# Weight products on transposed x first, channel mixing applied to their result

**Profiler page.** The page is one execution under the profiler, slowest core; times in us unless marked ns, Lnnn a source line. Parts: engine busy times, 40 slices in busy tenths (PEclk is TensorE's granted clock), DMA queues, the critical chain, the costliest instruction groups (busy, mean ns, idle before and its releaser), DMA issues.

```text
span 1074.3 us, 16995 instructions
## 1 busy us (share of the span) xinstructions
PE 1043.5 (97%) x6289; PEld 1037.5 (97%) x6289; DVE 543.5 (51%) x1298; ACT 201.2 (19%) x404; POOL 206.8 (19%) x138
## 2 busy tenths in 40 slices
PE   2799999999999999999999999999999999999998
PEld 1799999999999999999999999999999999999998
DVE  5854554554554554554554554554554554554551
ACT  5311211211211211211211211211211211211210
POOL 4621211211211211211211211211211211211210
PEclk9999999999999999999999999999999999999999
DMA  6621221221221221221221221221221221221200
GB/s 189 235 86 46 83 85 45 83 85 45 83 85 45 83 85 45 83 85 45 83 85 45 83 85 45 83 83 48 83 85 46 82 85 46 82 85 46 83 40 40
DMA packets 41836, 82.43 MB, mean 77 GB/s; under 512 B 13626, under 2 KB 24890, under 8 KB 41658
## 3 DMA queue, kind: packets, MB, share of 16 engines
q1 hardware_dynamic: 41826, 82.30, 23.9%
HBM read 46.46 MB, written 35.68 MB: 76 GB/s over the span
## 4 chain that ended last, share of the span: by engine, by line
PE 96%; DVE 2%; issue 1%; DMA 1%; ACT 0%; SPq 0%; DVEq 0%
PE ps_main L337 25%; PE ps_main L336 25%; PE ps_main L338 25%; PE ps_main L345 8%; PE ps_y L329 6%; PE ps_y L328 6%; DMA mix_space<-in_mix_w 1%; PE ps_main L409 1%; DVE y_parts L235 0%; PE ps_main L350 0%; DVE y_parts L579 0%; DMA mix<-mix_space 0%; DVE y_sb L569 0%; DVE mix_parts L558 0%; DVE y_sb L565 0%
## 5 line engine op out<-in xcount | busy, mean ns | idle before, releaser
L336 PE MATMUL ps_main<-w_hi,y_parts 128*128 128x388 f32 (+1 forms) x1536 | 526.0, 342 | 0.0
L337 PE MATMUL ps_main<-w_lo,y_parts 128*128 128x388 f32 (+1 forms) x1536 | 521.2, 339 | 0.0
L338 PE MATMUL ps_main<-w_hi,y_parts 128*128 128x388 f32 (+1 forms) x1536 | 520.1, 339 | 0.0
L336 PEld LDWEIGHTS ps_main<-w_hi,y_parts 128*128 128x128 f32 x1536 | 289.3, 188 | 2.3
L337 PEld LDWEIGHTS ps_main<-w_lo,y_parts 128*128 128x128 f32 x1536 | 289.7, 189 | 0.0
L338 PEld LDWEIGHTS ps_main<-w_hi,y_parts 128*128 128x128 f32 x1536 | 289.2, 188 | 0.0
L514 POOL TENSOR_TENSOR x_sb<-x_sb,bias_out 128x1024 f32<-128x1024 f32 x64 | 153.5, 2398 | 252.4 <-DVE x_lo L553 252.4
L436 ACT CAST y_parts<-y_sb 128x512 fp32r<-128x512 f32 x128 | 79.3, 620 | 378.6 <-DVE y_sb L569 378.6
L328 PE MATMUL ps_y<-mix_parts,x_hi 128*128 128x256 f32 x508 | 127.7, 283 | 10.9 <-DVE mix_parts L558 5.8
L510 POOL TENSOR_TENSOR mix_parts<-mix,mix_parts 128x128 fp32r<-128x128 f32 x62 | 28.7, 463 | 559.0 <-ACT mix_parts L432 559.0
L574 DVE TENSOR_TENSOR y_parts<-y_sb,y_parts 128x512 fp32r<-128x512 f32 x128 | 88.6, 692 | 87.8 <-ACT y_parts L436 87.7
(11 more groups left out here) (68 smaller groups left out, 470.3 us busy)
## 6 DMA issues: line engine op xcount, KB each, us to landing
x_sb<-in_x SPq DMA_DIRECT2D x64, 512.0 KB, 4.0
result<-x_sb SPq DMA_DIRECT2D x64, 512.0 KB, 2.7
bias_y<-agg_b_rows SPq DMA_DIRECT2D x64, 64.0 KB, 3.2
w_stage<-in_wide SPq DMA_DIRECT2D x4, 776.0 KB, 6.9
agg_w_rows<-mix_space SPq DMA_DIRECT2D x1, 2048.0 KB, 11.1
mix<-agg_w_rows SPq DMA_DIRECT2D x120, 16.0 KB, 2.2
w_stage<-in_wide SPq DMA_DIRECT2D x2, 768.0 KB, 11.6
mix_space<-in_mix_w SPq DMA_DIRECT2D x1, 650.0 KB
```

The source lines that it names most:

```text
L336: nc.tensor.matmul(dst, y_hi[:, u, cols], w_hi[:, c, piece], start=c == 0, stop=False)
L337: nc.tensor.matmul(dst, y_hi[:, u, cols], w_lo[:, c, piece], start=False, stop=False)
L338: return nc.tensor.matmul(dst, y_lo[:, u, cols], w_hi[:, c, piece], start=False, stop=c == DC - 1)
```

**Starting point.**

- time, median of 3 runs: 1076.33 us (1075.97 to 1076.43)
- span of the profiled execution: 1074.3 us, mean granted TensorE clock 0.999
- busy: TensorE / VectorE / ScalarE / GpSimd: 1043.5 / 543.5 / 201.2 / 206.8 us
- chain that ended last: TensorE 96%, VectorE 2%, DMA 1%, issue 1%
- DMA: 82.43 MB, mean 77 GB/s
- VectorE, mean of one: output adds L678 and L680, low part of x L553: 417 and 956 ns, 1271 ns
- GpSimd, mean of one bias add L514: 2398 ns

**Task.**

```python
agg_w = jnp.einsum('bk,koi->boi', att, weight[..., 0])
agg_b = att @ bias_k
y = jnp.einsum('boi,bih->boh', agg_w, x) + agg_b[:, :, None]
logits = y @ W_router.T                      # softmax, top 2, renormalised: combine
h = jnp.einsum('nd,erd->ner', y, A)
expert_out = jnp.einsum('ner,eor->no', h * combine[:, :, None], B) * SCALING
out = x + y @ W_base.T + b_base + expert_out
```

**Modification.** The weight products take x itself, which comes a second time from memory as transposed tiles `xT`: z = x W^T, in one set of three banks. z is split into high and low parts and multiplied by the mixing matrix, nine products of 384 to 388 columns a tile, into three other banks. The channel bias times the column sums of the weights is a rank-one term: the sums are formed once, by 48 products against a matrix of ones; ScalarE multiplies them by the bias for each tile, GpSimd adds the result to x, and the routing adds its own share. `bias_y` and its loads are gone. The aggregation of the mixing weights uses plain float32 operands in four row groups, and its two halves stand between the first weight products. The first transfers are reordered.

```diff
-            def y_products(u, g, into=ps_y):
-                for j in range(HC):
-                    cols = slice((g * HC + j) * P, (g * HC + j + 1) * P)
-                    dst = into[:, j, :, :].rearrange("p k n -> p (k n)")
-                    nc.tensor.matmul(dst, x_hi[:, u, cols], mix_parts[:, u, :], start=True, stop=False)
-                    mm = nc.tensor.matmul(dst, x_lo[:, u, cols], mix_parts[:, u, :], start=False, stop=True)
-                mm.then_inc(y_mm, 1)
...
+            def z_products(u, k, h):
+                for c in range(h * STAGE_CHUNKS, (h + 1) * STAGE_CHUNKS):
+                    rows = slice(c * P, (c + 1) * P)
+                    dst = ps[:, Z_BANK + k, 0:width(k)]
+                    nc.tensor.matmul(dst, x_hi[:, u, rows], w_hi[:, c, columns(k)], start=c == 0, stop=False)
+                    nc.tensor.matmul(dst, x_hi[:, u, rows], w_lo[:, c, columns(k)], start=False, stop=False)
+                    mm = nc.tensor.matmul(dst, x_lo[:, u, rows], w_hi[:, c, columns(k)], start=False,
+                                          stop=c == DC - 1)
+                return mm
...
+            def column_sums(k, bank):
+                dst = ps[:, bank, 0:width(k)]
+                for c in range(DC):
+                    nc.tensor.matmul(dst, ones_r[:], w_hi[:, c, columns(k)], start=c == 0, stop=False)
+                    mm = nc.tensor.matmul(dst, ones_r[:], w_lo[:, c, columns(k)], start=False, stop=c == DC - 1)
+                mm.then_inc(sum_mm, 1)
+
+            def mixed(u, k):
+                dst = ps[:, O_BANK + k, 0:width(k)]
+                nc.tensor.matmul(dst, mix_hi[:, u, :], z_hi[:, columns(k)], start=True, stop=False)
+                nc.tensor.matmul(dst, mix_lo[:, u, :], z_hi[:, columns(k)], start=False, stop=False)
+                return nc.tensor.matmul(dst, mix_hi[:, u, :], z_lo[:, columns(k)], start=False, stop=True)
...
+            def aggregate(half):
+                for r in range(GROUPS):
+                    rows = slice(r * GROUP_ROWS, r * GROUP_ROWS + KERNELS)
+                    chain(ps[:, O_BANK + r, :], attT[rows, :], mix_w_sb[rows, half * BANK:(half + 1) * BANK], agg_mm)
...
+            aggregate(0)
             pe.wait_ge(x_lo_done, 1)
+            wait_split(pe, 0)
+            z_products(0, 0, 0)
+            for n in range(2):
+                pe.wait_ge(agg_done[n], 2)
+            aggregate(1)
+            wait_split(pe, 1)
+            z_products(0, 0, 1).then_inc(z_mm, 1)
+            pe.wait_ge(ones_done, 1)
+            pe.wait_ge(agg_b_done, 2)
+            column_sums(0, S_BANK)
...
             def tile(t, s, ahead, turn):
                 u = s % 2
                 if ahead >= 1:
                     pe.wait_ge(x_lo_done, t + 2)
+                    z_piece(1 - u, 0)
+                pe.wait_ge(z_lo_done, pieces(t, 2))
+                mixed(u, 2)
+                pe.wait_ge(hwT_hi_done, t + 1)
+                expert_products(hwT_hi, b_hi)
+                expert_products(hwT_hi, b_lo)
+                pe.wait_ge(hwT_lo_done, t + 1)
+                expert_products(hwT_lo, b_hi).then_inc(out_mm, 1)
+                if ahead >= 1:
+                    z_piece(1 - u, 1)
+                    pe.wait_ge(z_lo_done, pieces(t + 1, 0))
                     pe.wait_ge(mix_lo_done, t + 2)
...
+                    pe.wait_ge(out_done, t + 1)
+                    mixed(1 - u, 0).then_inc(ar_mm, 1)
+                    z_piece(1 - u, 2)
+                    pe.wait_ge(z_lo_done, pieces(t + 1, 1))
+                    mixed(1 - u, 1)
+                    pe.wait_ge(hw_done, t + 2)
+                    nc.tensor.transpose(hwT, hw[:], ident).then_inc(hwT_mm, 1)
```

The other engines in a tile (ScalarE, then GpSimd, then VectorE), and the order of the first transfers:

```diff
+                if ahead >= 1:
+                    z_high(t + 1, 0)
+                    act.wait_ge(x_biased, t + 1)
+                    bias_of(t + 1)
                 if ahead >= 2:
...
+                    x_high(s % 2)
                     act.wait_ge(mix_in[n], moved(its_turn, PAIR))
+                    act.wait_ge(out_mm, t + 1)
                     mix_high(n)
...
                 if ahead >= 1:
+                    z_high(t + 1, 1)
+                    gate(t + 1)
+                    z_high(t + 1, 2)
+                    hwT_high(t + 1)
...
+            def add_biases(t, s):
+                nc.gpsimd.tensor_tensor(x_sb[:, s, :], x_sb[:, s, :], bias_out[:], ALU.add).then_inc(x_based, 1)
+                pool.wait_ge(x_based, t + 1)
+                pool.wait_ge(row_bias_done, t + 1)
+                nc.gpsimd.tensor_tensor(x_sb[:, s, :], x_sb[:, s, :], row_bias[:], ALU.add).then_inc(x_biased, 1)
...
                 if ahead >= 1:
+                    z_low(t + 1, 0)
                 dve.wait_ge(x_biased, t + 1)
                 dve.wait_ge(out_mm, t + 1)
...
+                nc.vector.tensor_tensor(rest, ps[:, O_BANK + 1:O_BANK + 3, out_columns(1)[1]], rest,
                                         ALU.add).then_inc(out_done, 1)
+                if ahead >= 2:
+                    x_low(t + 2, s % 2)
+                if ahead >= 1:
+                    z_low(t + 1, 1)
+                    route(t + 1)
+                    z_low(t + 1, 2)
+                    hwT_low(t + 1)
...
+            sp.dma_start(xT_sb[:, 0, :], xT_tiles[0]).then_inc(xT_in[0], 16)
+            for n in range(STAGE):
+                load_weight(n)
+            sp.dma_start(xT_sb[:, 1, :], xT_tiles[1]).then_inc(xT_in[1], 16)
+            sp.wait_ge(zeroed, 2)
             for n in range(2):
+                sp.wait_ge(agg_done[n], 4)
             load_first_mix(0)
             load_first_mix(1)
+            load_weight(4)
+            load_weight(5)
```

More of the change, by code:

```diff
@@ L43 @@
 CUTS = (0, 384, 772, WIDE)
+PIECES = 3
 SLOTS = 4
@@ L163, in build @@
         agg_done = [sem("agg_done_dve"), sem("agg_done_act")]
-        agg_b_out = sem("agg_b_out")
         agg_w_out = sem("agg_w_out")
-        mix_zeroed = sem("mix_zeroed")
         w_hi_done = sem("w_hi_done")
         w_lo_done = [sem("w_lo_done_dve"), sem("w_lo_done_pool")]
+        sum_mm = sem("sum_mm")
+        sum_done = sem("sum_done")
         x_in = [sem(f"x_in{s}") for s in range(SLOTS)]
+        xT_in = [sem(f"xT_in{s}") for s in range(2)]
         mix_in = [sem(f"mix_in{s}") for s in range(SLOTS)]
-        bias_y_in = [sem(f"bias_y_in{s}") for s in range(SLOTS)]
         stored = [sem(f"stored{s}") for s in range(SLOTS)]
@@ L192, in build @@
         out_done = sem("out_done")
-        ROUTE_STEPS = 8
-        AGG_BANKS = CH * CH // BANK
-        QUARTER = MIX_COLS // 4
         wide_chunks = wide.rearrange("(c p) n -> p c n", p=P)
         weights = []
-        for k in range(3):
+        for k in range(PIECES):
             piece, width = slice(CUTS[k], CUTS[k + 1]), CUTS[k + 1] - CUTS[k]
@@ L226, in over_tiles, with pieces, columns, width @@
                 tile(TILES - SLOTS + s, s, SLOTS - 1 - s, TILES // SLOTS - 1)
[L228 to L236, removed]
         def moved(turn, dmas=1):
             return turn * (16 * dmas) + 16 * dmas
-        def halves(t, g):
-            return t * HALVES + g + 1
+        def pieces(t, k):
+            return t * PIECES + k + 1
+        def columns(k):
+            return slice(CUTS[k], CUTS[k + 1])
+        def width(k):
+            return CUTS[k + 1] - CUTS[k]
         block = ctx.enter_context(nc.Block())
@@ L276, in _ @@
             sp.dma_start(small_sb[:], small).then_inc(small_in, 16)
[L277 to L289, removed]
+            for r in range(GROUPS):
+                rows = slice(r * GROUP_ROWS, r * GROUP_ROWS + KERNELS)
+                sp.dma_start(mix_w_sb[rows, :], mix_w[r * KERNELS:(r + 1) * KERNELS, :]).then_inc(mix_w_in, 16)
+            sp.dma_start(xT_sb[:, 0, :], xT_tiles[0]).then_inc(xT_in[0], 16)
[3 more added lines that the diff above has]
+            sp.wait_ge(zeroed, 2)
             for n in range(2):
-                sp.wait_ge(agg_done[n], AGG_BANKS // 2)
+                sp.wait_ge(agg_done[n], 4)
             load_first_mix(0)
             load_first_mix(1)
[L294 to L300, removed]
-            load_weight(6)
-            sp.dma_start(agg_w_dram.rearrange("(b i) o -> b (i o)", b=BATCH), agg_w).then_inc(agg_w_out, 16)
+            load_weight(4)
+            load_weight(5)
+            sp.dma_start(bias_out[:], b_base.partition_broadcast(P)).then_inc(bias_out_in, 16)
+            load_x(0)
+            load_weight(6)
+            sp.wait_ge(x_lo_done, 1)
+            sp.dma_start(xT_sb[:, 0, :], xT_tiles[2]).then_inc(xT_in[0], 16)
+            load_x(1)
+            load_first_mix(2)
+            load_first_mix(3)
+            sp.wait_ge(x_lo_done, 2)
+            sp.dma_start(xT_sb[:, 1, :], xT_tiles[3]).then_inc(xT_in[1], 16)
+            load_x(2)
+            sp.dma_start(agg_w_dram.rearrange("(b i) o -> b (i o)", b=BATCH), agg_w[:]).then_inc(agg_w_out, 16)
+            load_x(3)
             sp.wait_ge(agg_w_out, 16)
@@ L332, in piece_products @@
```

(215 more changed lines are left out.)

253 lines of the change are left out of this document (84 added, 169 removed).

**Predicted.** TensorE was taken to bound the loop, busy for 1043.5 of 1074.3 us. Some 19 us from the loop and about 8 from the start, 27 off 1076.3, gave 1049 us, with a range of 1037 to 1062.

**Effect.** Run time went down by 2.5%.

| | before | after |
|---|---|---|
| time, median of 4 runs each | 1076.15 us (1075.94 to 1076.43) | 1049.61 us (1048.31 to 1050.75) |
| ratio, 95% interval | | 0.9753 (0.9739 to 0.9767) |
| span of the profiled execution | 1074.3 us | 1046.1 us, its own time 1048.31 us |
| busy: TensorE / VectorE | 1043.5 / 543.5 us | 1030.5 / 448.7 us |
| busy: ScalarE / GpSimd | 201.2 / 206.8 us | 279.3 / 400.4 us |

A forecast was written before the change was run, and what follows sets the result against it.

The forecast's parts named there:

- The loop, 19 us forecast: Each tile: 16 channel products (1.9 us) give way to nine mixing products (1.6 us), saving some 19 us in 63 tiles.
- The route from logits to hw, with 1 to 2 us to spare: In each tile: must end within the last weight piece and one mixing group, 4.8 us; it took 1.5 us before.
- the slower way, to 1113 us: In each tile: hw or z's low part comes 1 us late, 64 us return, about 1113 us; chance of slower 0.06.
- The start, "about 8 us better, column sums included": Before the loop: weight products no longer wait for mixing weights, y and its split; about 8 us better, net of column sums.
- 48 column-sum products are added, 8.6 us: At the start on TensorE: 48 added products at 0.18 us each cost 8.6 us.
- The aggregation "multiplies plain float32 and is slower": At the start: the aggregation gets slower with plain float32, the last two weight pieces still issued behind it; no size given.
- Weight products ahead of the mixing: At the start: they need only transposed x and a split weight, so most of tile 0 runs while weights still arrive.
- These transfers set the pace: At the start: arriving weight transfers pace tile 0; ScalarE had waited 4.05 us for one at 32.06.

**Why the prediction was right in sum and wrong in three of its terms.**

The main cause: TensorE sets the pace in every tile, and its work per tile became 0.32 us shorter, because 16 products of 256 columns at 0.12 us (1.9 us) gave way to nine of up to 388 at 0.177 us (1.6 us). The traces show 16.12 us a tile before and 15.80 after. With two unused products of 352 columns added to each tile of the changed kernel the tile took 16.12 us again and the time was 1068.6 us: 19.0 of the 26.5 us gained came back, with all else of the change in place. The other 7.5 us are the start, and 6.2 us came off the kernel of before when it was given the new aggregation alone.

- **The loop, 19 us forecast.** Right: 18.9 us over the 61 even intervals between tiles in the traces, and 1.8 more in the last one. Both paces were read from the chain of waits, not from mean durations, which are about 340 ns for the same products and would have given nonsense.
- **The route from logits to hw, with 1 to 2 us to spare.** Right: it takes 1.9 us instead of 1.5, since two small VectorE steps for the bias took the place of one copy, and still ends 2.2 us before TensorE asks for it. VectorE's low part of x ahead of it was put at 1.27 us and took 1.95, which the slack covered. No wait recurs in the loop, so the slower way, to 1113 us, didn't open.
- **The start, "about 8 us better, column sums included".** 7.5 us by the start of the second tile's expert products, 71.27 before and 63.80 after. But the figure is right by luck, because errors in its terms offset each other: the 8 us, with 8.6 us of column sums against them, ask for 16.6 us from the weight products' earlier start alone, and 5 to 6 were measured.
- **"48 column-sum products are added, 8.6 us".** Mis-sized. With 45 of the 48 left out the kernel was only 2.0 us faster (1047.6 us). Behind the first 16 TensorE waits 2.7 us for the low part of a weight from GpSimd; without them that wait is 5.3 us, and for the others new waits step in. So 5.1 us of the 8.0 turned into waits for low parts of weights and of the mixing matrix, and 0.5 went to weight products at half pace behind the longer wait.
- **The aggregation "multiplies plain float32 and is slower".** Right of the products and wrong in sign for the start. The new aggregation alone, put into the kernel before, took 6.2 us off it (1069.9 us). It needs no split of the mixing weights, and those splits, with the larger transfer ahead of them, were what the attention waited for on VectorE: TensorE's wait for it fell from 7.2 to 1.6 us, and the aggregation began 7.2 us earlier, at 10.28 instead of 17.45. How much is the splits' and how much the transfer's wasn't tried. The diff showed the split removed, and the trace of before showed the wait; I looked only at the cost of the products. That cost is 1.4 us there, 5.4 us of products instead of 4.0. In the changed kernel the first half of the aggregation takes about 2.5 us and the second 1.2, 3.7 in all and no more than before.
- **Weight products ahead of the mixing.** It was taken as the start's only gain, and it is one of two. With them held back until the mixing matrix was loaded, the kernel took 1054.8 us, 5.2 more (6.1 by the traces, at the second tile's expert products).
- **"These transfers set the pace".** Only half right. With the sums in, TensorE's longest wait after its work began is 2.7 us, and it is for GpSimd; the late transfer shows in the chain of waits only when the column sums are out, as 6.14 us ahead of ScalarE's and GpSimd's parts of the split.

6.2 us for the aggregation, 5.2 for the order and 2.0 lost to the sums make 9.4, and 7.5 are there. Such parts need not add up where one wait covers another; what the missing 1.9 us are wasn't tested. Beside the aggregation not much is left: 5.9 of the 7.5 us at the second tile are reached by the new aggregation in the kernel of before, and the earlier weight products, the column sums and all else of the change make a net 1.6 us.

The second half of the aggregation of after, four products of 512 columns with eight rows each, in the chain of waits:

```profile
17.15 1.17 PE ps L322 x8
```

The Trainium skill, page TensorE: Matmul & The Clock Gate, section "Part 3: Packing small matmuls — row/col tiling", states that products of few rows placed in separate 32-row strips of the array run at the same time. The trace agrees as far as it goes: four of them, each in the trace as two instructions, need 1.17 us, where eight times 512 columns one behind the other, at the 0.177 us that 388 columns take here, would be an estimated 1.9 us.

**What to carry to other kernels.**

Where one engine fills the loop, price a change by what each instruction moves the end of the chain, and check every new dependence for its slack; that forecast the loop to 2 us. A start is different: it is a net of transfers and conversions on several engines, removed products turn into waits (here 5.1 of 8.0 us), so name for each term what runs beside it, and count removed preparation (splits, casts, larger transfers) as well as added products. When products are regrouped, few wide ones are worth more than many narrow ones with the same columns: nine mixing products cut in half cost 23.9 us.

**What the runs showed of the hardware.**

**Products of 128 to 194 columns all moved the end by 0.11 us.** Per product with a stationary operand of 128 x 128 loaded each time: 0.177 us at 388 columns, 0.119 at 256, 0.11 at 192 or 194, and 0.11 for the transposition with 128. The nine mixing products cut into eighteen halves cost 23.9 us in the whole kernel (1073.5 us), nearly all that the change had brought.
The Trainium skill, page TensorE: Matmul & The Clock Gate, section "LDWEIGHTS (loading the stationary operand)", gives the load of a stationary operand as its columns divided by 1.2, in ns: an estimate of 107 ns for 128, which fits the 0.11 us measured. The records of the loads in the trace last 188 ns each and overlap one another, so like those of the products they don't give the pace.

**TensorE runs at half pace in places, and the granted clock shows only some of them.** The windows of the kernel after (us, busy of each engine, granted clock, DMA share, GB/s):

```profile
10.00:15.00 5.00, 4.20 (x16) 2.65 (x14) 4.17 (x7) 3.47 (x4) 0.00 (x0) 1.00 1.07 395
25.00:30.00 5.00, 3.86 (x16) 3.87 (x17) 5.00 (x3) 2.92 (x3) 1.08 (x1) 0.76 1.06 392
30.00:35.00 5.00, 5.00 (x27) 5.00 (x26) 1.09 (x2) 0.99 (x2) 3.95 (x2) 0.90 1.02 401
```

The same for the changed kernel with 45 of the 48 column-sum products left out:

```profile
25.00:30.00 5.00, 3.95 (x12) 3.95 (x13) 5.00 (x3) 2.90 (x3) 1.00 (x1) 0.50 1.05 388
```

From 12.97 on, the first twelve weight products of the kernel after are 0.32 us apart, nearly twice 0.177, with a granted clock of 1.00. From 27.7 to 31 they are 0.32 apart again, after a wait of 2.7 us and some eight products at full pace, and there the granted clock is 0.50 (from 28 to 30), the 1.2 GHz level. The chain of waits at the end of the second stretch:

```profile
30.18 0.33 PE ps L290
...
31.13 0.18 PE ps L290
```

Some eleven products at 0.32 instead of 0.177 are 1.6 us. With the sums left out the wait is 5.3 us, the granted clock is 0.50 already from 24 on, in the wait, and the 24 products behind it take 6.45 us instead of 5.90. So the slower products come on top of the wait, and more so behind the longer one; that the wait is their cause is read from these two traces and wasn't tested by itself.

**VectorE and GpSimd hold each other up.** VectorE's low part of x takes 1.22 us in the kernel before, where GpSimd is idle beside it, and 1.95 in the one after; GpSimd's low part of the mixing matrix takes 0.46 before and 1.46 after. The timelines of GpSimd and of VectorE after:

```profile
507.48 2.40 POOL L516 TENSOR_TENSOR x_sb<-x_sb,row_bias 128x1024 f32<-128x1024 f32 x1 [9.63 <-ACT row_bias L420]
...
509.01 1.95 DVE L552 TENSOR_TENSOR x_lo<-xT_sb,x_hi 128x1024 fp32r<-128x1024 f32 x1
509.83 1.46 POOL L509 TENSOR_TENSOR mix_lo<-mix,mix_hi 128x128 fp32r<-128x128 f32 x1
```

GpSimd's add ends at 509.88; 1.22 us after about 509.75 is 510.96, where VectorE ends, and only then does GpSimd's small step get through, by 511.29. VectorE's output adds, which read one operand from PSUM, stand beside the same add of GpSimd and keep the 0.42 and 0.96 us that they took before. The Trainium skill, page SBUF — State Buffer, section "Who interferes with whom", states that the two share a pair of ports and that it is an exclusive lock; these durations agree with that. It costs the time nothing in the loop, as neither is on the chain there.
